# Row maxima of the third layer's attention: pairs of half-height matmuls in place of single full-height ones

**Profiler page.** One profiled execution on the slowest core, in us unless ns is written; L12 is line 12 of the kernel. 1 busy time (PEld: TensorE's weight loads), 2 busy tenths in 40 slices (PEclk: granted clock), 3 DMA queues, 4 the chain that ended last, 5 costly groups with the idle time before them and its releaser, 6 DMA issues. The chain is left out here.

```text
span 5624.1 us, 70473 instructions
## 1 busy us (share of the span) xinstructions
PE 4490.3 (80%) x25730; PEld 1822.3 (32%) x25730; DVE 3735.0 (66%) x6102; ACT 2192.7 (39%) x3298; POOL 1803.2 (32%) x1155
## 2 busy tenths in 40 slices
PE   5887887628799888788999899988994776667775
PEld 2222222303122235432222222224442444444442
DVE  6787887674677221246777677742234999889995
ACT  1666665202366412433555445531111333333331
POOL 1100000020000000003555455530002888778882
PEclk7999999859799999997999899988996888777777
DMA  4110110001200003242020102021005000000000
GB/s 128 26 28 17 20 28 27 0 0 47 49 15 8 21 4 105 88 149 55 20 49 20 44 16 49 20 85 38 0 28 112 9 9 8 4 11 9 9 6 20
DMA packets 198890, 193.98 MB, mean 34 GB/s; under 512 B 66540, under 2 KB 170413, under 8 KB 197931
## 3 DMA queue, kind: packets, MB, share of 16 engines
q1 hardware_dynamic: 198570, 189.77, 13.0%
HBM read 123.53 MB, written 59.89 MB: 33 GB/s over the span
## 5 line engine op out<-in xcount | busy, mean ns | idle before, releaser
L1101 ACT ACTIVATE a2e_st<-ps,fp_cols 128x512 f32<-128x512 f32 (+1 forms) x832 | 546.5, 685 | 555.5 <-PE ps L978 555.4
L778 DVE TENSOR_REDUCE a2mx_part<-ps 128x1 f32<-128x512 f32 x1088 | 581.1, 569 | 239.0 <-PE ps L760 236.4
L903 POOL TENSOR_TENSOR a2acc<-a2acc,a2e_st 128x1536 f32<-128x1536 f32 (+1 forms) x176 | 618.9, 3517 | 325.9 <-ACT a2e_st L1101 323.7
L2140 ACT ACTIVATE e_heads<-ps 128x1024 f32<-128x1024 f32 (+1 forms) x416 | 403.0, 1020 | 777.6 <-PE ps L2096 777.6
L2193 POOL TENSOR_TENSOR sum_a<-e_heads 128x1024 f32<-128x1024 f32 (+1 forms) x208 | 489.4, 2353 | 615.4 <-ACT e_heads L2140 614.8
L2197 POOL TENSOR_TENSOR sum_a<-sum_a 128x512 f32<-128x512 f32 (+5 forms) x624 | 508.9, 816 | 48.9
L786 DVE CUSTOM_DVE_ANT_0 ps<-ps,pad_row 128x512 f32<-128x512 f32 (+1 forms) x816 | 458.5, 604 | 90.8 <-PE ps L760 78.6
L2085 PE MATMUL ps<-q_heads,k_heads 96*128 96x128 bf16 (+1 forms) x3328 | 310.8, 252 | 258.1 <-ACT e_heads L2140 171.3
L978 PE MATMUL ps<-a2q_st,a2k_st 128*128 128x512 f16 (+3 forms) x1664 | 494.5, 383 | 15.2 <-issue 10.3
L2176 DVE TENSOR_TENSOR e_heads<-e_heads,ps 128x2048 f32<-128x2048 f32 (+1 forms) x208 | 475.7, 2287 | 7.2
L1003 PE MATMUL ps<-a2e_st,a2v_st 128*64 128x512 f32 (+1 forms) x1664 | 449.7, 620 | 0.0
(11 more groups left out here) (362 smaller groups left out, 6983.6 us busy)
## 6 DMA issues: line engine op xcount, KB each, us to landing
w<-in_L_ffn_w SPq DMA_DIRECT2D x16, 1024.0 KB, 7.4
a2q_st<-scr_q SPq DMA_DIRECT2D x54, 256.0 KB, 4.7
a2k_st<-scr_k SPq DMA_DIRECT2D x15, 800.5 KB, 10.9
a2v_st<-scr_v SPq DMA_DIRECT2D x5, 1664.0 KB, 18.4
scr_k<-k_part SPq DMA_DIRECT2D x32, 256.0 KB, 2.4
scr_q<-q_part SPq DMA_DIRECT2D x32, 256.0 KB, 2.4
scr_o<-a2on SPq DMA_DIRECT2D x32, 256.0 KB, 2.2
attended<-scr_o SPq DMA_DIRECT2D x4, 2048.0 KB, 20.2
```

The source lines that it names most:

```text
L778: last = dve.tensor_reduce(to, src, AX.X, ALU.max)
L903: eng.tensor_tensor(a, first, e_st[0:kw, t % E_SLOTS, heads_, :], ALU.add).then_inc(mine, 1)
L1101: last = act.activation(to, src, ACT.Exp, scale=exp_scale[0:kw, :])
L2140: act.activation(e_st[0:kw, u % E_SLOTS, HP * half:HP * half + HP, :], half_unit(u, half), ACT.Exp).then_inc(exp_done, 1)
```

**Old kernel.**

- median of three runs: 5629.56 us (5627.03 to 5632.2)
- profiled execution: 5625.82 us, span 5624.1 us
- the 16 steps of the third layer's attention: about 2580 to 3732 us of the span, 72 us each
- TensorE, VectorE, ScalarE, GpSimd busy in 2650 to 2725 us: 72.34, 53.38, 38.15, 46.69 us of 75
- granted TensorE clock there, as a share of full speed: 1.00
- opening stage's matmuls and reductions: 2529 to 2580 us, VectorE busy 34.93 us of 51, clock 0.50

**Computes.**

```python
Q = split_heads(queries @ Wq.T + bq)      # 16 heads of width 64
K = split_heads(keys @ Wk.T + bk)
V = split_heads(values @ Wv.T + bv)
e = jnp.einsum('bhmd,bhnd->bhmn', Q, K)
a = jax.nn.softmax(e, axis=-1)
```

**Change tried.** For heads of width 64 a maximum tile is now computed from the product of the upper parts alone, 64 rows high. Two heads' tiles are issued one behind the other, one on rows 0-63 and one on rows 64-127. For this chunk 1 moves its product to rows 64-127, and rows 0-63 hold the maximum's three rows, constants in the keys on rows 0-31 (the maximum's unit), and zeros; chunk 1 is contracted over 128 rows instead of 67. The pair waits until both of the two banks are free. Places are now after heads 1, 2 and 3, a pair at each. The other layers' attentions keep their form.

```diff
@@ -674,10 +674,15 @@
     groups = heads // HG
     per_chunk = min(P // dh, len(products))
     chunks = [products[i:i + per_chunk] for i in range(0, len(products), per_chunk)]
+    wide = dh == 64
     rows = [len(c) * dh for c in chunks]
-    assert rows[-1] + 3 <= P
-    m_row, m_chunk = rows[-1], len(chunks) - 1
-    wide = dh == 64
+    m_chunk = len(chunks) - 1
+    first_row = [0] * len(chunks)
+    if wide:
+        first_row[m_chunk] = P - dh
+    m_row = 0 if wide else rows[-1]
+    contracted = [P if wide else r + (3 if ch == m_chunk else 0) for ch, r in enumerate(rows)]
+    assert max(contracted) <= P
     pv_banks = 2 if wide else 1
     own_sum = columns == dh
     beside = wide
@@ -695,7 +700,10 @@
     Q_SLOTS = 4
     STEPS = 2 * TB
     more = groups > 2
-    PER_TILE = (1, 2, 2, 1)
+    PER_TILE = (0, 1, 1, 1) if wide else (1, 2, 2, 1)
+    ABREAST = 2 if wide else 1
+    TILES = [(a * ABREAST + side, d, c) for a in range(HG // ABREAST) for d in range(TB) for c in range(KC)
+             for side in range(ABREAST)]
     PIECES = {1: {2: 0}, 2: {2: 0, 3: 1}, 3: {1: 0, 2: 1, 3: 2}}[taken]
     TURN_AT = 11
     RECIPS = 4
@@ -730,7 +738,8 @@
             for ch, pairs in enumerate(chunks):
                 for n, pair in enumerate(pairs):
                     from_ = src[pair[side], bass.ds(g * (HG * dh), HG * dh), cols]
-                    sp.dma_start(dst[n * dh:(n + 1) * dh, ch], from_.rearrange("(h d) t -> d h t", d=dh)).then_inc(sem, 16)
+                    at = first_row[ch] + n * dh
+                    sp.dma_start(dst[at:at + dh, ch], from_.rearrange("(h d) t -> d h t", d=dh)).then_inc(sem, 16)
 
         def load_k(sp, slot, g, sem):
             load_parts(sp, k_st[:, slot], k_scr, 1, g, slice(0, S), sem)
@@ -750,26 +759,34 @@
             sp.dma_start(q_st[m_row:m_row + 3, s % Q_SLOTS, m_chunk, :, :],
                          m_scr[split.dt].rearrange("c (h u) q -> c h (u q)", h=HG)).then_inc(m_in, 16)
 
-        def scores_for_max(pe, s, at, u, c, smax_done, smax_ready):
-
-
-            j, d = divmod(u, TB)
-            count = (at * UNITS + u) * KC + c
-            if count >= SMAX_N:
-                pe.wait_ge(smax_done, count - SMAX_N + 1)
-            pe.matmul(C.ps[:, SMAX + count % SMAX_N, 0:chunk_cols(c)],
-                      q_st[0:rows[0], s % Q_SLOTS, 0, j, d * P:(d + 1) * P],
-                      k_st[0:rows[0], s // TB % 2, 0, j, c * TW:c * TW + chunk_cols(c)],
-                      start=True, stop=True).then_inc(smax_ready, 1)
+        def scores_for_max(pe, s, at, place, smax_done, smax_ready):
+
+
+            count = at * UNITS * KC + place * ABREAST
+            if count + ABREAST > SMAX_N:
+                pe.wait_ge(smax_done, count + ABREAST - SMAX_N)
+            for side in range(ABREAST):
+                j, d, c = TILES[place * ABREAST + side]
+                if wide:
+                    r = slice(side * dh, (side + 1) * dh)
+                    q = q_st[r, s % Q_SLOTS, 0, j, d * P:(d + 1) * P]
+                    k = k_st[r, s // TB % 2, m_chunk if side else 0, j, c * TW:c * TW + chunk_cols(c)]
+                else:
+                    q = q_st[0:rows[0], s % Q_SLOTS, 0, j, d * P:(d + 1) * P]
+                    k = k_st[0:rows[0], s // TB % 2, 0, j, c * TW:c * TW + chunk_cols(c)]
+                pe.matmul(C.ps[:, SMAX + (count + side) % SMAX_N, 0:chunk_cols(c)], q, k,
+                          start=True, stop=True).then_inc(smax_ready, 1)
 
         def turn_maxima(pe, at, m_step, mT_ready):
 
             pe.wait_ge(m_step, 5 * (at + 1))
             pe.transpose(mT, m_parts[:, :, :].rearrange("p c u -> p (c u)"), C.ident16[split.dt][:, :]).then_inc(mT_ready, 1)
 
-        def max_unit(dve, s, at, u, c, smax_ready, smax_done):
+        def max_unit(dve, s, at, t, smax_ready, smax_done):
             n = s % TB
-            count = (at * UNITS + u) * KC + c
+            j, d, c = TILES[t]
+            u = j * TB + d
+            count = at * UNITS * KC + t
             w = chunk_cols(c)
             dve.wait_ge(smax_ready, count + 1)
             src = C.ps[:, SMAX + count % SMAX_N, 0:w]
@@ -818,8 +835,9 @@
 
 
         with phase(nc, "k_in", "q_in", "later_in", "m_out", "m_in", "smax_ready", "smax_done", "m_step", "mT_ready", "mrow_ready",
-                   "masks_ready", "cleared") as (block, k_in, q_in, later_in, m_out, m_in, smax_ready, smax_done, m_step,
-                                                 mT_ready, mrow_ready, masks_ready, cleared):
+                   "masks_ready", "cleared", "rows_cleared") as (
+                block, k_in, q_in, later_in, m_out, m_in, smax_ready, smax_done, m_step,
+                mT_ready, mrow_ready, masks_ready, cleared, rows_cleared):
             @block.gpsimd
             def _(pool):
                 if masks is not None:
@@ -837,7 +855,11 @@
                     pool.affine_select(out=view, in_=view, compare_op=ALU.not_equal, fill=1.0, base=-(dh % 32),
                                        pattern=[[-32, HG], [0, 32]], channel_multiplier=1).then_inc(cleared, 1)
                 pool.wait_ge(cleared, 2)
-                pool.memset(k_st[m_row:m_row + 3, 1, m_chunk, :, :], split.unit)
+                if wide:
+                    pool.memset(k_st[0:32, 1, m_chunk, :, :], split.unit)
+                    pool.memset(k_st[32:64, 1, m_chunk, :, :], 0.0)
+                else:
+                    pool.memset(k_st[m_row:m_row + 3, 1, m_chunk, :, :], split.unit)
 
             @block.sync
             def _(sp):
@@ -846,6 +868,8 @@
 
                 load_q(sp, 1, 0, later_in)
                 load_v(sp, 0, 0, later_in)
+                if wide:
+                    sp.wait_ge(rows_cleared, 1)
                 turn_in(sp, 0, 0, mrow_ready, m_out, m_in)
                 sp.wait_ge(m_in, 16)
                 sp.wait_ge(later_in, 16 * (n_prod + 1))
@@ -854,19 +878,22 @@
             def _(pe):
                 pe.wait_ge(k_in, 16 * n_prod)
                 pe.wait_ge(q_in, 16 * n_prod)
-                for u in range(UNITS):
-                    for c in range(KC):
-                        scores_for_max(pe, 0, 0, u, c, smax_done, smax_ready)
+                for place in range(UNITS * KC // ABREAST):
+                    scores_for_max(pe, 0, 0, place, smax_done, smax_ready)
                 turn_maxima(pe, 0, m_step, mT_ready)
 
             @block.vector
             def _(dve):
-                dve.memset(k_st[m_row:m_row + 3, 0, m_chunk, :, :], split.unit)
+                if wide:
+                    dve.memset(k_st[0:32, 0, m_chunk, :, :], split.unit)
+                    dve.memset(k_st[32:64, 0, m_chunk, :, :], 0.0)
+                    dve.memset(q_st[0:64, :, m_chunk, :, :], 0.0).then_inc(rows_cleared, 1)
+                else:
+                    dve.memset(k_st[m_row:m_row + 3, 0, m_chunk, :, :], split.unit)
                 if masks is not None:
                     dve.wait_ge(masks_ready, TB)
-                for u in range(UNITS):
-                    for c in range(KC):
-                        max_unit(dve, 0, 0, u, c, smax_ready, smax_done)
+                for t in range(UNITS * KC):
+                    max_unit(dve, 0, 0, t, smax_ready, smax_done)
                 cut_maxima(dve, 0, smax_done, m_step, mT_ready, mrow_ready, m_out)
 
         ahead_of = range(1, STEPS + (1 if more else 0))
@@ -974,7 +1001,7 @@
                     to = C.ps[0:kw, ST + count % ST_N, :]
                     ks = slice(kt * P, kt * P + kw)
                     for ch in range(len(chunks)):
-                        r = rows[ch] + (3 if ch == m_chunk else 0)
+                        r = contracted[ch]
                         last = pe.matmul(to, k_st[0:r, s // TB, ch, j, ks], q_st[0:r, s % Q_SLOTS, ch, j, :], start=ch == 0,
                                          stop=ch == m_chunk)
                     if masks is not None and kt // TB == s % TB:
@@ -1029,7 +1056,7 @@
 
                 spread_at = {1: 0} if spreads == 1 else {7: 0, 9: 1} if spreads else {}
                 for s in range(STEPS):
-                    ahead = UNITS * KC if s + 1 in ahead_of else 0
+                    ahead = UNITS * KC // ABREAST if s + 1 in ahead_of else 0
                     next_one = 0
                     if s:
                         pe.wait_ge(m_in, 16 * s)
@@ -1057,7 +1084,7 @@
 
                             for _ in range(PER_TILE[j]):
                                 if next_one < ahead:
-                                    scores_for_max(pe, s + 1, s, *divmod(next_one, KC), smax_done, smax_ready)
+                                    scores_for_max(pe, s + 1, s, next_one, smax_done, smax_ready)
                                     next_one += 1
                             if kt == TURN_AT and j == 0 and s + 1 in ahead_of:
                                 turn_maxima(pe, s, m_step, mT_ready)
@@ -1161,7 +1188,7 @@
                         dve.wait_ge(masks_ready, TB * (s + 1))
```

(2 more changed lines are left out.)

**Predicted.** TensorE was the limit before; with pairs, VectorE's 50 us plus 16 us of refills made 66 us against 57.6 us. About +9 us a step, +145 us over 16 steps, plus some 10 us, gave 5780 us, range 5670 to 5860 us.

**Outcome.** Run time went up by 4.8%.

| | before | after |
|---|---|---|
| median of four runs | 5629.84 us | 5899.34 us |
| lowest and highest | 5627.03, 5632.2 us | 5895.77, 5900.91 us |
| span of the profiled execution | 5624.1 us | 5894.0 us |
| third layer's attention, first to last score matmul | 2580.3 to about 3732 us | 2589.9 to 4004.9 us |

The kernel became slower: ratio 1.0481, 95% interval 1.0468 to 1.0495, that is +269.5 us. The 16 steps grew from 1152 to 1415 us, 72.0 to 88.4 us each, which is 263 us; the opening stage ends 9.6 us later. Nothing else in the profile has moved by more than a few us.

A forecast was written before the change was run, and what follows sets the result against it.

The forecast's parts named there:

- the opening stage: Stage before the 16 steps, where the same chain runs alone: some 10 us more.
- the refill of the two banks: Third layer's attention: VectorE stands still while TensorE refills both banks, 0.5 us a pair, 32 refills adding 16 us a step.
- additions taken as nine of 0.985 us a step: VectorE's work while maxima run in a step: nine additions of 0.985 us, within about 50 us.
- VectorE's total against TensorE's total over a step: Third layer's attention, maxima's part of a step: VectorE's work with refills 66 us, against 57.6 us.
- The saving: TensorE, wide maximum tiles: two matmuls share a time, saving 24 x 0.22 us, about 5.3 us a step, some 85 us.
- the clearing: Extra clearing at the start: should mostly hide behind the first loads.
- The zeros: Lower halves contracted with zeros in the score matmuls: they add rows, not columns, and should cost nothing.

**Why the prediction was wrong.**

**Direction and mechanism.** The forecast was slower by 150 us, from the refill of the two banks: as a pair waits for both, VectorE stands still each time until TensorE has filled them again. The kernel became slower by 269.5 us (1.0481). The pairs' own cost is real, but it is 77.7 us and not the main cause. The pairs alone would have made the kernel slower, as forecast, but three quarters of what was measured came from something that the forecast didn't have.

**The main cause.** It is that VectorE's instructions with two inputs in SBUF now arrive just after GpSimd has started its 3.42 us addition, and wait it out. In a typical step of the profile after, two additions take 3.81 us instead of 0.68 us (28 in 16 steps), and a subtraction in the cut of the maxima, the short work behind a step's last reduction, takes 3.30 us (0.17 us before). TensorE waits for them, for 4.42, 4.42 and 3.18 us in that step. Its granted clock was 1.00 before the first of these idle times and 0.50 in the 5 us behind it; behind the other two it was 0.61 and 0.54 for some 4 us. The number that shows it: with GpSimd's additions cut to 16 columns and everything else as in the changed kernel the time is 5692.84 us, so 206.5 of the 269.5 us are gone, 125.5 us of idle time and 77.5 us of busy time of TensorE by the windows over the steps, whose clock rose from 0.92 to 0.98. With the kernel before cut the same way the time moves by only 12 us, to 5615.12 us. And with GpSimd at full length, but VectorE's addition replaced by a reduction of the same 512 columns that reads one tensor, the time is 5776.25 us: the additions' holds alone were worth 123 us.

**The step that failed: additions taken as nine of 0.985 us a step, the cut of the maxima at nothing.** The prediction carried the additions' mean duration over from the kernel before as if it were their work. The work is 0.68 us, and the rest was already a hold by GpSimd, mostly a short one. A duration that contains a wait for another engine depends on when the two engines meet, and the change moved that. The cut of the maxima had no term. In the profile before, four of its five instructions take 0.17 to 0.22 us; the last has a mean of 0.58 us, and that mean too hides holds, 14 times 0.18 us and twice 3.41 us. In the changed kernel another of the five took 3.30 us in every step.

A second fault lies in how the sum was made. It set VectorE's total against TensorE's total over a step. The additions' mean rose to 1.228 us, and put into that sum it would have added 9 x 0.243 = 2.2 us a step, 35 us in all, where the holds of the additions cost 123 us. A hold stops TensorE at one place, and VectorE's spare time elsewhere in the step doesn't give it back; and TensorE's clock had no term.

**The cut's share.** Between the run with the one-tensor reduction and the one with short GpSimd additions lie 83 us, or 5.2 us a step. By their traces 50 us are TensorE's idle time behind the held subtraction (3.2 us in each step), and 28 us are longer busy time; its other idle times agree within 3 us. The hold was not taken away alone: a form of the subtraction that reads one tensor was held as long as before and took 5772.36 us.

**The refill: right in kind, too large.** The prediction put it at about 9 us a step and 145 us in all. With no holds in either kernel, pairs cost 77.7 us, of which the opening stage is about 10 us, so some 4.3 us a step. The two parts, by the windows over the steps: 96.6 us more idle time and 24.6 us less busy time. The prediction had 32 refills of 0.5 us added in full to VectorE's work. VectorE's idle time in front of a pair's first reduction, where TensorE had been waiting, is 0.48 us in these traces, so the 0.5 us itself was right. But VectorE's idle time in front of all reductions grew by only 127 us without holds (239.8 to 367.0 us), 8 us a step and not 16: it had waited for TensorE there already. How much of the 77.7 us comes from the common wait, and how much from tiles that come two at a time, no run separates.

**The saving: too large.** The prediction took 0.22 us off for each wide pair. From a wide pair's first matmul to the next score matmul pass 0.32 us (3028.23 - 3027.91 in the profile after), against 2 x 0.22 us for two single tiles. A pair saves 0.12 us, 2.9 us a step for the wide ones instead of 5.3 us. The Trainium skill, in "TensorE: Matmul & The Clock Gate", section "Part 3: Packing small matmuls — row/col tiling", has matmuls on different row groups starting some 4 ns apart. The trace agrees, the two of a wide pair start 3 ns apart (the median of 384 pairs). The 0.1 us that a pair takes above a single full-height tile lies between the pair and the full-height matmul behind it; no run here shows why.

**The opening stage and the clearing.** Forecast "some 10 us more"; the first score matmul came at 2589.9 instead of 2580.3 us, 9.6 us later. With each tile waiting for its own bank it came at 2575.8 us, so this part was the common wait, and the clearing of the rows cost nothing that is seen.

**The zeros.** The second chunk of a score, which holds the third product and the maximum, is contracted over 128 rows instead of 67, the added ones zeros. Its matmuls have a median of 379 ns in both traces; that they cost nothing was right.

**What the common wait is worth in the full kernel.** With each tile of a pair waiting for its own bank the time was 5875.03 us, 24 us less: in the steps TensorE was idle for 59 us less, but busy for 46 us more, as its tiles no longer went side by side. With VectorE's other work moved behind the pairs it was 5843.66 us, 56 us less. Neither removes the holds, and neither comes near 5630 us.

**What stays open.** How the pairs moved the meeting is seen in the traces, but not tested. The second addition of a step stands at the same place in the program in both kernels. In the kernel before it began 0.43 us after GpSimd had finished with the same key tile; in the kernel after it begins 0.16 us after GpSimd has started on the next one. With that work one place later it began 0.76 us after GpSimd's start and took 3.21 us instead of 3.81. No run kept the pairs and GpSimd's full length and moved the additions out of GpSimd's way, which would show what pairs cost in a kernel that one would keep.

**What to carry to other kernels.**

Before a mean duration goes into a sum, compare it with the shortest case of the same instruction. If the mean is higher, it contains a wait, and a change of order can shrink or multiply it. Where VectorE stands between TensorE and its banks and shares the time with long GpSimd instructions, count each VectorE instruction that can be held at GpSimd's full length, not at its own, and see whether TensorE has anything else to issue in that time. Here it had not: one hold stopped TensorE for 4.42 us, still for 4.28 us when each tile waited for its own bank, and a stretch at a clock of 0.50 came on top. Count such holds one by one and by their place; a sum over a whole step hides them.

**What the runs showed of the hardware.**

A VectorE instruction of 128x16 fp32 elements took 3.30 us when it came 0.15 us after the start of a GpSimd addition of 3.42 us, and 0.17 us otherwise. A held addition of 128x512 ended 0.55 us behind the end of GpSimd's addition in each of the four traces that have both at full length, wherever the two met: 0.16 us after GpSimd's start it took 3.81 us, after 0.76 us 3.21, after 1.09 us 2.89, after 2.51 us 1.47 and after 3.00 us 0.98 us. It went the other way too: in the kernel before, an addition of GpSimd that began 0.04 us behind one of VectorE took 3.95 us instead of 3.42 (2858.33 and 2858.29 us).

Held were instructions with two tensors in SBUF (added, 3.81 us; scaled and subtracted, 3.30 us; subtracted, 3.41 us) and, not expected, one that scaled a single SBUF tensor, fp32 to fp32 (3.31 us). Not held, though they began while an addition of GpSimd ran, were reductions from SBUF to a column (26 of 26 took 0.63 us), reciprocals of one fp32 SBUF tensor (14 of 14 took 0.94 us in the kernel after) and operations on one SBUF and one PSUM tensor (28 of 28 took 0.68 us).

The Trainium skill, in "SBUF — State Buffer", section "SBUF: two separate sides", describes a pair of ports shared by VectorE and GpSimd as an exclusive lock, held for a whole instruction; VectorE wants it when it reads two SBUF tensors or runs in a mode that uses both of its ports. The traces agree with the first condition in every case above. The Trainium skill, in "SBUF — State Buffer", section "Who interferes with whom", counts the scaling of a tensor among the instructions that can run in the second way, and the 3.31 us agree with that; the runs here don't show which mode the instruction ran in.

The lower clock was not tied to one long idle time of TensorE. In the kernel with short GpSimd additions, where no hold was left, TensorE was idle for 1.28, 0.64, 0.43 and 1.22 us within 10 us before 3068.27 us, and a window from 3068.2 to 3072 us has a granted clock of 0.55, after 1.00 in the microsecond before it:

```profile
3067.00:3068.00 1.00, 0.00 (x0) 0.00 (x0) 1.00 (x2) 0.87 (x2) 0.00 (x0) 1.00 0.00 0
3068.20:3072.00 3.80, 3.80 (x12) 0.67 (x12) 0.57 (x3) 0.69 (x1) 0.00 (x0) 0.55 0.00 0
```
